# Two attention layers with routed feed-forward networks: filler products, one normalisation, a bias load and the meetings between stages are rearranged

### Which function is being tuned?

```python
x = x + xattn0(layernorm(x), ctx)    # 16 heads of 16: softmax over own rows and over ctx, mixed by a gate, @ Wo
x = x + ffn0(layernorm(x))           # argmax over 8 experts, relu(x W1[e] + b1[e]) W2[e] + b2[e]
x = x + xattn1(ctx, ctx, layernorm(x))   # one head of 256 over ctx
x = x + ffn1(layernorm(x))           # argmax over 16 experts, 112 places each, relu(x w1[e]) w2[e] times the gate
```

### What does the change do?

- A stage ends with one meeting, and without GpSimd's drain (`no_gpsimd_drain=True`); `phase` is gone. The semaphores of `attention0` are cleared by GpSimd at the start of its stream in `ffn0`; those of the other stages are no longer cleared.
- `b2` is loaded by SyncE in `ffn0`, behind the loads of the first four tiles, instead of at the end of `attention0`.
- In step B + 1 of `attention0`, `norm` of batch b - 4 stands between the two halves of `normalise` instead of behind both, and seven identity products instead of two stand behind `turn`.
- In step B + 2 of `attention1`, seven identity products stand ahead of the wait for the normalised rows of the last batch; the four behind that turn are gone, and the four of step B + 3 are three.
- In `ffn1` VectorE writes the hidden values of e - 1 ahead of the result of e - 2.

```diff
-        def phase(run, *args):
-
-            g.phase_sems = []
-            run(*args)
-            if g.used_sems:
-                nc.clear_and_free_semaphores(g.used_sems)
-            nc.all_engine_barrier()
-            g.used_sems, g.phase_sems = g.phase_sems, None
...
-            phase(attention0, nc, a, g)
-            phase(ffn0, nc, a, g)
+            g.phase_sems = g.first_sems = []
+            attention0(nc, a, g)
+            g.phase_sems = None
+            ffn0(nc, a, g)
...
-        block = phase.enter_context(nc.Block())
+        block = phase.enter_context(nc.Block(no_gpsimd_drain=True))
...
                     load_down(E0 // 2, E0)
-                    sp.dma_start(g_.b2, a["L0_ffn_b2"].rearrange("(o e) d -> o e d", o=1).broadcast_to((P, E0, D))).then_inc(g_.s_b2, 16)
...
                     normalise(b - 3, 0)
+                    if b.c == B + 1:
+                        r.norm(dve, b - 4, xs)
                     normalise(b - 3, 1)
-                if (b - 4).real() and (b - 2).real():
+                if (b - 4).real() and (b - 2).real() and b.c != B + 1:
                     r.norm(dve, b - 4, xs)
...
                     if b.c > B:
-                        g_.keep_busy(bank[2], 2)
+                        g_.keep_busy(bank[2], 7 if b.c == B + 1 else 2)
...
                     for c in range(4):
                         load(Item(0, c, TILES))
+                    sp.dma_start(b2, a["L0_ffn_b2"].rearrange("(o e) d -> o e d", o=1).broadcast_to((P, E0, D))).then_inc(g.s_b2, 16)
...
+                    nc.clear_and_free_semaphores(g.first_sems)
                     tile_steps(pool, step)
...
                     if (b - 3).real():
                         n = b - 3
+                        if n.c == B - 1:
+                            g.keep_busy(bank[0], 7)
                         pe.wait_ge(s["xn3"], n.count(1, 1))
...
-                        elif b.c > B + 1:
-                            g.keep_busy(bank[0], 4)
+                        elif b.c == B + 3:
+                            g.keep_busy(bank[0], 3)
                         r.count(pe, b - 4)
```

More of the change, by code:

```diff
@@ L203, in program @@
             ffn0_views(g)
-            phase(attention0, nc, a, g)
-            phase(ffn0, nc, a, g)
+            g.phase_sems = g.first_sems = []
+            attention0(nc, a, g)
+            g.phase_sems = None
+            ffn0(nc, a, g)
         g.x_first = [sb(f"e1_x_in{k}", [C1, ROW1]) for k in range(2)]
-        phase(attention1, nc, a, out, g)
-        phase(ffn1, nc, a, out, g)
+        attention1(nc, a, out, g)
+        ffn1(nc, a, out, g)
 def ffn0_views(g):
@@ L1352, in tile_steps @@
                 steps(engine, step, TILES, 6, TILES - 3, end, 4)
-            block = nc.Block()
+            block = nc.Block(no_gpsimd_drain=True)
             with block:
@@ L1992, in step @@
                 def step(e):
+                    if (e - 1).real():
+                        n = e - 1
+                        dve.wait_ge(s["up"], n.count(2, 2))
+                        if (n - 2).real():
+                            dve.wait_ge(s["down"], (n - 2).count(1, 1))
+                        nc.vector.tensor_scalar(hid[n.parity][:, KF // 2:KF, :], bank[2 * n.parity + 1][:, 0:4 * C1].rearrange("p (f t) -> p f t", f=KF // 2),
+                                                0.0, None, ALU.max).then_inc(s["hid_v"], 1)
                     if (e - 2).real():
@@ L2000, in step @@
                                                        in1=rows[:, D:2 * D], op0=ALU.mult, op1=ALU.add).then_inc(s["down_copy"], 1)
-                    if (e - 1).real():
-                        n = e - 1
-                        dve.wait_ge(s["up"], n.count(2, 2))
-                        if (n - 2).real():
-                            dve.wait_ge(s["down"], (n - 2).count(1, 1))
-                        nc.vector.tensor_scalar(hid[n.parity][:, KF // 2:KF, :], bank[2 * n.parity + 1][:, 0:4 * C1].rearrange("p (f t) -> p f t", f=KF // 2),
-                                                0.0, None, ALU.max).then_inc(s["hid_v"], 1)
                 steps(dve, step, E1, 4, E1 - 1, E1 + 2, 4)
```

1 line of the change is left out of this document (removed).

### What did one profiled run look like?

One profiled execution on the slowest core, in us unless ns is written; L12 is line 12 of the kernel. 1 busy time (PEld: TensorE's weight loads), 2 busy tenths in 40 slices (PEclk: granted clock), 3 DMA queues, 4 the chain that ended last, 5 costly groups with the idle time before them and its releaser, 6 DMA issues. The chain is left out here.

```text
span 762.5 us, 19483 instructions
## 1 busy us (share of the span) xinstructions
PE 712.6 (93%) x6753; PEld 581.2 (76%) x6754; DVE 424.1 (56%) x1269; ACT 333.1 (44%) x884; POOL 216.4 (28%) x359
## 2 busy tenths in 40 slices
PE   5789999999999999999978899998999989999995
PEld 4557777777777777776667798896888878999994
DVE  4557887777888777887743232222688860111111
ACT  1326675665666666666532143332455541011010
POOL 3202233322323322332110033333365530111111
PEclk8969999999999999999967999999999998999999
DMA  6737545345664445654317469934566624999940
GB/s 175 187 103 204 141 127 133 96 129 164 175 168 124 121 135 147 174 133 125 118 51 228 158 180 269 281 108 121 169 215 207 203 87 118 315 335 342 343 142 18
DMA packets 100391, 129.04 MB, mean 169 GB/s; under 512 B 23362, under 2 KB 85547, under 8 KB 100176
## 3 DMA queue, kind: packets, MB, share of 16 engines
q1 hardware_dynamic: 91822, 116.73, 51.8%
q0 software_dynamic: 3824, 8.46, 3.4%
q10 hardware_dynamic: 4658, 2.73, 1.5%
HBM read 74.68 MB, written 24.80 MB: 130 GB/s over the span
## 5 line engine op out<-in xcount | busy, mean ns | idle before, releaser
L758 DVE TENSOR_REDUCE neg_max<-psum 112x2 f32<-112x750 f32 x128 | 119.6, 934 | 10.4 <-PE psum L892 8.4
L552 ACT ACTIVATE probs<-psum 112x448 f32<-112x448 f32 (+1 forms) x192 | 100.4, 542 | 35.4 <-PE psum L911 29.9
L911 PEld LDWEIGHTS psum<-stacks 102*128 102x128 bf16 (+1 forms) x1024 | 64.6, 101 | 39.4 <-ACT probs L552 13.0
L911 PE MATMUL psum<-stacks 102*128 102x112 bf16 (+1 forms) x1024 | 82.5, 218 | 2.3 <-ACT probs L552 2.3
L892 PE MATMUL psum<-stacks 96*128 96x487 bf16 (+1 forms) x256 | 76.9, 383 | 3.7 <-DVE neg_max L759 1.4
L1999 DVE SCALAR_TENSOR_TENSOR e_y<-psum,e_x_in 112x256 f32<-112x256 f32 x16 | 7.7, 484 | 97.9 <-PE psum L2047 97.9
L2033 PEld LDWEIGHTS psum<-e_xt,rings 128*128 128x128 f32 x512 | 59.5, 192 | 2.2 <-ACT e_xt L1979 1.3
L2033 PE MATMUL psum<-e_xt,rings 128*128 128x112 f32 x512 | 59.7, 275 | 0.9 <-ACT e_xt L1979 0.9
L2047 PE MATMUL psum<-rings,e_hid 128*112 128x256 f32 x256 | 57.9, 379 | 1.3 <-DVE e_hid L2006 1.3
L944 PE MATMUL psum<-rings 128*128 128x375 f32 x128 | 47.5, 494 | 5.4 <-ACT xt L563 5.4
L926 PE MATMUL psum<-probs,rings 128*32 128x112 f32 (+2 forms) x1536 | 52.2, 270 | 0.0
(11 more groups left out here) (231 smaller groups left out, 1427.6 us busy)
## 6 DMA issues: line engine op xcount, KB each, us to landing
rings<-in_L_ffn_w SPq DMA_DIRECT2D x32, 1024.0 KB, 6.9
stacks<-rings SPq DMA_DIRECT2D x96, 243.5 KB
ct_dram<-rings SPq DMA_DIRECT2D x16, 375.0 KB, 4.6
a_ct<-ct_dram SPq DMA_DIRECT2D x16, 375.0 KB, 5.0
a_ctx<-in_ctx SPq DMA_DIRECT2D x16, 375.0 KB
stacks<-q_parts SPq DMA_DIRECT2D x93, 56.0 KB
rings<-in_ctx SPq DMA_DIRECT2D x16, 256.0 KB
w<-in_L_ffn_W SPq DMA_DIRECT2D x8, 512.0 KB, 6.1
```

The lines of the kernel that those rows point to most:

```text
L552: nc.scalar.activation(probs[k % PROBS][0:keys, :, :], src, ACT.Exp, scale=DH ** -0.5).then_inc(s["exp_done"], 1)
L758: nc.vector.tensor_reduce(neg_max[:, 0, h:h + 2], psum[0:T, pair:pair + 2, 0:S], AX, ALU.max, negate=True)
L911: last = nc.tensor.matmul(bank[4 + k % 2][0:wide, j * T:(j + 1) * T], k_flat[n.third][:, first:first + wide], q_stack[n.third][:, h, :], s ...
```

### How long did it take before?

| | us |
|---|---|
| median of three runs | 763.62 (762.0 to 766.87) |
| the profiled execution | 764.17 |
| its span, first to last instruction | 762.5 |
| TensorE busy in the span | 712.6 (93%) |
| VectorE, ScalarE, GpSimd busy | 424.1, 333.1, 216.4 |
| mean granted clock of TensorE | 0.965 of full |

### What was predicted before the run?

TensorE was taken as busy nearly all the time, losing to low-clock stretches and to standing still, notably at stage ends. Terms summed to 15.2 us, taken from 764.2 to give 749.0 us, range 745.5 to 755.0.

### What happened to the run time?

The edit saved 1.6% of the run time.

| | before | changed |
|---|---|---|
| median of the runs on one chip | 763.64 us | 751.78 us (750.09 to 753.92, four runs) |
| ratio, 95% interval | | 0.984 (0.981 to 0.986) |
| the profiled execution, its span | 764.17, 762.5 | 753.92, 752.0 |
| mean granted clock in it | 0.965 | 0.976 |

The forecast was 749.0 us with a range of 745.5 to 755.0 and 0.84 for faster by over 1%. The time lies inside the range, 2.8 us above the forecast. The profiled execution is the longest of its four. In the experiments an execution over 1.5% above the fastest of its kernel is left out of the ratio; that is only the profiled one of two_fillers.

A forecast was written before the change was run, and what follows sets the result against it.

The forecast's parts named there:

- Normalisation ahead: Step B + 1 of attention0: earlier norm and five more identity products bring TensorE's turn forward, clock staying 1.00; 0.95 us.
- the string up to the slots: attention0, from the turn of r_rows to the slots of B + 2: work at full instead of low clock saves 2.1 us.
- Slots of B + 2: attention0: these slots take 9.8 us at full clock instead of 14.3, saving 4.5, plus 0.3 behind them.
- Rival A: Clock holds over the drain of B + 1 but falls in the slots of B + 2: 751.6 to 753.0 us; chance 0.18.
- Rival B: Clock falls in step B + 1 as before, filled or not, losing 8.3 us: 757.3 us; chance 0.12.
- End of attention0: Shorter last filler with GpSimd's drain and the b2 load gone: 1.4 us; one meeting instead of two: 0.3.
- term 6: b2 loaded in ffn0: cost from 0 to 4.1 us if it lands late for VectorE's addition; taken as 0.
- Rival C: b2 lands late in ffn0 and VectorE stands up to 4.1 us: 751 to 753 us; chance 0.07.
- Drain of attention1: Seven products fill most of TensorE's 2.38 us idle; with the meeting and clearing, gain 0.5 to 1.5, taken as 1.2 us.
- term 4: End of attention0: last filler of 7.16 us falls to 5.5 to 5.8, drain and b2 load go; 1.4 us, between 0 and 1.6.
- term 7: Drain of attention1: fillers hold the clock and the scatter comes some 0.5 us forward; gain taken as 1.2 us.
- Rival D: Slower: the clock falls at the start of attention1 and waits keep it low, cancelling the 15.2 us; chance 0.03.

The follow-up runs named there:

- two_fillers: Changed kernel with two identity products instead of seven behind the turn in step B + 1, normalised rows still early: 751.62 us, ratio 0.984.
- norm_late: Changed kernel with norm of batch b - 4 behind both halves of normalise again, the seven identity products kept: 750.41 us, ratio 0.984.
- b2_back: Changed kernel with the load of the down biases b2 at the end of attention0 again: 753.99 us, ratio 0.988.
- meetings_back: Changed kernel with the old stage ends (GpSimd's drain, clearing and second meeting), bias load and fillers as changed: 753.09 us, ratio 0.988.
- neither: Changed kernel with both step B + 1 edits undone (two identity products, norm behind both halves): 755.81 us, ratio 0.991.
- only_b1: Kernel before with only the two step B + 1 edits (seven identity products, norm between the halves): 759.73 us, ratio 0.997.
- a1_fill_old: Changed kernel with the identity products in the drain of attention1 as before the change: 750.4 us, ratio 0.984.
- starts_filled: Changed kernel with more identity products at the starts of ffn0 and ffn1 and in the drain of attention1: 746.43 us, ratio 0.979.

### Why was the prediction right, and where it was off?

The stretches of the changed kernel against those of the one before give each term.

1. *Normalisation ahead* (0.95) *and the string up to the slots* (2.1): the turn in B + 1 came 0.96 us earlier against the end of the slots before it (4.80 to 3.84), the string behind it took 3.99 instead of 6.1. Right. Only the reason was too narrow: I gave the clock to the early rows and the five products together. norm_late and two_fillers show that the earlier rows or the products alone mostly do it.
2. *Slots of B + 2* (4.5, and 0.3 behind): 14.3 to 9.8, and 0.3. Right. Rival A did not happen: the logits waited 1.9 us for `probs` in these slots (groups by line below) and the clock stayed at 1.00. Rival B, a fall in B + 1 as before, did not happen in the profiled execution either; two_fillers shows it at 61.8 in stretch b. The idles between groups that the cited section of the Trainium skill names are there; the fall it leads one to expect is not.

```profile
L905 PE MATMUL psum<-stacks 102*128 102x112 bf16 (+1 forms) x56 | 4.5, 215 | 1.9 <-ACT probs L544 1.8
```

3. *End of attention0* (1.4 + 0.3): 1.2. The filler took 5.62, as estimated, but it no longer ended the stage: the last scatter was issued 5.1 us behind the turn of its rows (408.02 to 413.10), since the one ahead of it stands behind a wait for the padding: its own places were ready at 407.1, and it went at 411.81 (the row names the last batch's `r_place_i`, which happened to end just before). The landing, at 417.4, came behind the filler's end at 416.84. The step that was wrong is that I gave `b2` a price only where it goes to (term 6) and "done away with" where it leaves: there it is worth 1.9 us (b2_back), and the drain with the second meeting another 1.3 to 1.4 (meetings_back). With the clock low neither is worth anything (neither: 0.3), and the edits of B + 1 alone bring 5.3 of 9.1 (only_b1).
4. *End of ffn0* (1.1): 1.0. *`b2` in ffn0* (0): issued at 422.42, landed 5.2 later at 427.6, wanted at 430.04. Right, with more room than forecast. Rival C did not happen.
5. *Drain of attention1* (1.2): 0.8 in stretch f, nothing in g, and 1.6 lost in h. The sign was wrong for this execution. *End of ffn1* (1.3 + 2.1): 1.5 and 2.1.
6. What no term held: the low clock around the two boundaries did not go. At `ffn0` it moved from the filler to the products, at `ffn1` half of it did. In term 4 I saw that the 7.16 us were a filler at a low clock and counted it won (the bound of 0 was "the clock falls again there"); in term 7 likewise. k and l of the first pair of profiles are 3.5 and 3.5, 6.7 and 6.9. In the nine profiles of the changed kernel and its variants with unfilled starts (all between changed and a1_fill_old but only_b1) this costs 1.6 us on average in c and 1.3 in h (each c less 7.9, each h less 4.5), 2.9 together. Rival D had the mechanism, a fall at a start, but looked at `attention1` alone.
7. The anchor. I set the sum against 764.2, the execution I had, and called its 0.5 above the median nothing. The kernel before has since shown medians of 762.45 to 762.76 on 11 to 17 runs, 1.5 us lower; stretch a, where nothing was changed, scatters from 362.8 to 366.7, nearly all of it ahead of the first score products of step 2 (31.4 to 34.7).

Measured terms without the falls are 14.5 instead of 15.2. 749.0 + 0.7 + 2.9 - 1.5 = 751.1, against 751.8 and 752.3 measured: the forecast was low by the falls. That it was low by only 2.8 us is luck: from the later medians the same sum gives 747.5, 4.3 too low, and the slow reference hid a part of that.

### What carries over to other kernels?

A low clock that lies under filler in one profile is not gone when the filler gets short: it can land on the products behind, so both places must be kept busy, and such a fall is priced as chance times cost, from several profiles. Where several things end a stage at nearly the same time (a filler, a drain, a transfer that lands), edits are worth something only together, and a load that leaves a place must be priced there too. When a string gets faster, ask which transfers were sized to hide behind the slow one.

### What did the runs show of the hardware?

- The clock fell around both boundaries in all eleven profiles with the old fillers there, and at neither in two of the three with more. In which microsecond it falls differs from execution to execution, and the length of a single idle time doesn't tell: at the start of `ffn0` TensorE stood 0.94, 1.43 and 0.51 us in the changed kernel, whose clock fell, and 1.12, 0.82 and 0.86 in starts_filled, whose clock didn't.
- In the drain of `attention0`, behind 2.15 us it fell in both profiled executions that have them, behind 1.19 in one, and behind 1.03 it did not.
- The last scatter's completion came within 0.2 us of that of a megabyte issued ahead of it on another queue, twice (415.8 and 415.7, 417.2 and 417.4).
- Eight writes of 353 KB from one SyncE queue took 12 to 12.6 us to issue, 1.5 to 1.6 each.
